# The wide self-attention of layer 1 makes its scores once: rows scaled on GpSimd, transposed on TensorE

**Profile.** How to read it: one execution, slowest core, us unless ns; L and a number is a source line. 1 busy time by engine, 2 the same in 40 slices (tenths; PEclk the granted TensorE clock), 3 DMA queues, 4 the chain that set the end, 5 groups by cost and what they waited for, 6 DMA issues and landing times. The chain is left out here.

```text
span 2083.9 us, 40685 instructions
## 1 busy us (share of the span) xinstructions
PE 1608.4 (77%) x15649; PEld 942.2 (45%) x15649; DVE 1129.1 (54%) x2346; ACT 921.3 (44%) x1908; POOL 690.1 (33%) x605
## 2 busy tenths in 40 slices
PE   5988973899998416878996697458888888889736
PEld 3654651333343416833555365323444444444525
DVE  2763754888783345478443475435555555554144
ACT  3644731677776122211552254224555555555204
POOL 1532541000000254546442000113455454555215
PEclk9997985899999657989998689658999999999857
DMA  4001014221210431200000000131122121211202
GB/s 115 2 1 31 2 31 106 43 38 34 43 29 2 144 126 57 56 0 0 2 1 1 0 2 17 38 96 32 33 53 53 33 49 37 56 32 24 81 12 58
DMA packets 61988, 81.72 MB, mean 39 GB/s; under 512 B 18944, under 2 KB 44712, under 8 KB 61032
## 3 DMA queue, kind: packets, MB, share of 16 engines
q1 hardware_dynamic: 59368, 74.16, 13.8%
q0 software_dynamic: 2432, 4.99, 1.0%
HBM read 45.00 MB, written 14.36 MB: 28 GB/s over the span
## 5 line engine op out<-in xcount | busy, mean ns | idle before, releaser
L1552 DVE TENSOR_REDUCE ta_mxp<-ps 128x1 f32<-128x401 f32 x512 | 264.4, 569 | 264.3 <-PE ps L1467 261.5
L1971 DVE TENSOR_REDUCE ac_mxp<-ps 128x2 f32<-128x802 f32 x256 | 239.6, 986 | 60.9 <-PE ps L1894 59.0
L1997 ACT ACTIVATE w<-ps 128x512 f32<-128x512 f32 (+1 forms) x416 | 215.1, 603 | 86.9 <-PE ps L1910 74.0
L1575 ACT ACTIVATE ta_prob<-ps 128x2048 f32<-128x2048 f32 (+1 forms) x112 | 196.6, 1755 | 120.6 <-PE ps L1507 120.6
L1894 PE MATMUL ps<-kflat,ac_qb 48*128 48x401 bf16 x512 | 111.1, 359 | 52.3 <-DMA kflat<-kd 27.5
L1028 POOL TENSOR_TENSOR a_prob<-a_prob,a_inv 128x512 f32<-128x512 f32 (+1 forms) x128 | 103.0, 826 | 128.2 <-DVE a_inv L970 128.2
L1503 PE MATMUL ps<-qxf,ta_k 32*128 32x256 f32 (+1 forms) x1664 | 133.6, 405 | 12.8 <-ACT ta_shiftT L1593 9.2
L1467 PE MATMUL ps<-ta_kb,ta_qb 96*128 96x401 bf16 x512 | 130.4, 354 | 12.9 <-DMA ta_kb<-ta_kh 12.1
L1639 POOL TENSOR_TENSOR yT<-ta_prob 128x1024 f32<-128x1024 f32 x40 | 94.0, 2350 | 138.1 <-ACT ta_prob L1575 117.0
L1910 PE MATMUL ps<-ac_qb,kflat 50*128 50x256 bf16 x768 | 122.8, 277 | 12.3 <-ACT w L1997 4.7
L1639 POOL TENSOR_TENSOR z<-ta_prob 128x1024 f32<-128x1024 f32 x40 | 94.1, 2353 | 107.1 <-ACT ta_prob L1575 87.4
(11 more groups left out here) (370 smaller groups left out, 3404.9 us busy)
## 6 DMA issues: line engine op xcount, KB each, us to landing
ta_kb<-ta_kh SPq DMA_DIRECT2D x128, 100.1 KB
ta_kb<-ta_kl SPq DMA_DIRECT2D x64, 100.1 KB
kflat<-kd SPq DMA_DIRECT2D x32, 150.1 KB
e_wi<-in_e_in SPq DMA_DIRECT2D x1, 4096.0 KB, 12.7
e_wd<-in_e_down SPq DMA_DIRECT2D x2, 2048.0 KB, 15.6
kd<-c_part SPq DMA_DIRECT2D x36, 100.0 KB, 2.3
w<-in_w SPq DMA_DIRECT2D x1, 3328.0 KB, 24.9
w<-in_ctxT SPq DMA_DIRECT2D x2, 1601.0 KB, 15.5
```

Of the source, the lines that this page charges most:

```text
L1552: v.tensor_reduce(mxp[:, qt * G + g, c:c + 1], k.ps[:, turns.bank(slot), 0:401], AX.X, ALU.max).then_inc(scores_read.s, 1)
L1575: a.activation(prob[0:rows, n % 3, :, 0:w], k.ps[0:rows, 2:6, 0:w], ACT.Exp, scale=scale).then_inc(exp_done.s, 1)
L1971: v.tensor_reduce(mxp[:, :, j // 4, j % 4], k.ps[:, 2 * (m % 2):2 * (m % 2) + 2, 0:401], AX.X, ALU.max).then_inc(scores_read.s, 1)
L1997: a.activation(prob[0:rows, slot(s, u), :], k.ps[0:rows, 4 + n % 3, :], ACT.Exp, scale=scale).then_inc(exp_done.s, 1)
```

**Old kernel.**

- time, median of 3 runs: 2088.05 us (2086.72 to 2090.9)
- the profiled execution: 2086.2 us, span 2083.9 us
- granted TensorE clock over the span: 0.867
- the wide attention, first to last of its instructions: 977.5 us (first plain score, L536) to 1114.7 us (last division, L653)
- its steady part, 983 to 1108 us: PE busy 124.29 of 125.00 us, DVE 50.93, ACT 68.42, POOL 59.76, granted clock 0.99
- the first causal attention (`stage_turned`), 60 to 125 us: PE busy 65.00 of 65.00 us, DVE 50.35, ACT 46.25, POOL 37.10, granted clock 1.00
- in `stage_turned`, one instruction each: exponential of 128x256: 0.473 us and 0.203 us for its sum, begun 0.46 us apart; copy of 128x384 on VectorE 0.554 us, on ScalarE 0.491 us; copy of 128x256 on VectorE 0.397 us; reciprocal 0.168 us; negated maxima 0.170 us

**Computes.**

```python
def _L1_attn_ref(x, w_qkv, w_fproj, b_fproj, w_out, b_out):
    DIM = 128; HEADS = 16; DIM_HEAD = 64
    b, n, _ = x.shape                      # 4, 256
    scale = DIM_HEAD ** (-0.5)
    q, k, v = jnp.split(x @ w_qkv.T, 3, axis=-1)
    q, k, v = (to_heads(q), to_heads(k), to_heads(v))      # b, 16, n, 64
    q = q * cos + rotate_half(q) * sin + fenc
    k = k * cos + rotate_half(k) * sin + fenc
    dots = jnp.einsum('bhid,bhjd->bhij', q, k) * scale
    attn = jax.nn.softmax(dots, axis=-1)
    out = jnp.einsum('bhij,bhjd->bhid', attn, v)
    out = out.transpose(0, 2, 1, 3).reshape(b, n, INNER)
    return out @ w_out.T + b_out
```

**Patch.**

`stage_wide` is removed, and the wide attention calls `stage_turned` with 64 rows and 64 columns to a head and no mask. For each of the 32 pairs of heads it makes the scores once, queries on the partitions. VectorE takes the maxima of all 1024 columns in one instruction and negates them, ScalarE takes four exponentials of 256 columns, with the maximum as bias and the row sum accumulated, VectorE takes the reciprocal of the sums, and GpSimd multiplies the rows by it, 512 columns for each head. TensorE transposes the eight 128x128 blocks (f32), ScalarE copies those of one head to SBUF and VectorE those of the other, 512 columns each, TensorE weighs the values, and VectorE copies the output (256 columns). In one turn TensorE does the scores of pair i, the transposes of pair i-3 and the output of pair i-4. The probabilities lie in the columns of `w1` whose weights the projection has used.

```diff
-def stage_wide(nc, k, name, scale, q, kk, vv, spare, out):
...
             with ExitStack() as c2:
                 q2, k2, v2 = (sb_in(c2, n, [P, 8, B * N]) for n in ("q2", "k2", "v2"))
                 stage_project_rotary(nc, k, w1, wf, q2, k2, v2)
-                stage_wide(nc, k, "a2", 64 ** -0.5, q2, k2, v2, sub(w1, W1, "q"), o2)
+                stage_turned(nc, k, "a2", 64, 64, 64 ** -0.5, None, q2, k2,
+                             lambda b, t, j, g: v2[:, 2 * b + t, j * P + g * 64:j * P + (g + 1) * 64], o2, w1)
             stage_output(nc, k, [o2], sub(w1, W1, "o"), row("out"))
```

More of the change, by code:

```diff
@@ L483, in stage_project_rotary @@
     act.passed(len(vunits))
-def stage_wide(nc, k, name, scale, q, kk, vv, spare, out):
[L489 to L629, removed]
-                    a.wait_ge(logged.s, logged.at(s + 1))
-                    a.activation(inv[:, s % 2, :], sums[:, s % 2, N:2 * N], ACT.Exp, scale=-1.0).then_inc(inverted.s, 1)
-                for s in range(-3, NS):
-                    if 0 <= s + 2 < NS:
-                        shift(s + 2)
-                    if s >= 0:
-                        results(s)
-                    if 0 <= s + 2 < NS:
-                        exponent(s + 2)
-            @block.gpsimd
-            def _(g_):
-                def add(s):
-                    g_.wait_ge(exp_done.s, exp_done.at(s + 1))
-                    if s > 1:
-                        g_.wait_ge(sums_used.s, sums_used.at(s - 1))
-                    g_.tensor_tensor(both[:, s % 2, :, :], prob[:, s % 3, :, 0, :], prob[:, s % 3, :, 1, :],
-                                     ALU.add).then_inc(added.s, 1)
-                def divide(s):
-                    g_.wait_ge(inverted.s, inverted.at(s + 1))
-                    g_.wait_ge(out_read.s, out_read.at(s + 1))
-                    g_.tensor_tensor(out[:, s * N:(s + 1) * N], sums[:, s % 2, 0:N], inv[:, s % 2, :],
-                                     ALU.mult).then_inc(divided.s, 1)
-                for s in range(NS):
-                    add(s)
-                    if s > 0:
-                        divide(s - 1)
-                divide(NS - 1)
-    for s_, n_ in ((scores, 2 * NS), (scores_read, 2 * NS), (negmax, NS), (shift_t, NS), (shift_in, NS), (st_ready, NS),
-                   (exp_done, NS), (probs_used, NS), (sums_used, NS), (out_read, NS), (logged, NS), (inverted, NS),
-                   (divided, NS), (added, NS), (vec, NS)):
-        s_.passed(n_)
```

**Outcome.** New time over old: 0.984, so faster.

The changed kernel takes 2058.98 us (median of 4 runs, 2054.63 to 2061.09) against 2089.48 us (median of 4, 2086.72 to 2092.56): 30.5 us less, ratio 0.984 with a 95% interval of 0.981 to 0.987. The profiled spans are 2052.8 and 2083.9 us.

A forecast was written before the change was run, and what follows sets the result against it. TensorE was taken to bound the wide attention before and after: 2088 us, less 32 x (4.03 - 3.06) = 31 us, plus 2 us for filling and draining, gives 2059 us, range 2051 to 2067 us.

The forecast's parts named there:

- TensorE bounds the old stage: In the old wide attention TensorE is the bound: busy 124.29 of 125 us, 4.03 us for a step of two heads.
- What is removed, 2.05 us a step: In each old step, sums, transposed scores with their shift, and turning of the maxima take 2.05 us of TensorE and go.
- What is added, eight transposes at 1.08 us: On TensorE, eight transposes are added per pair at 1.08 us, scaled from six taking 0.81 us in the causal attention.
- What is kept, scores 1.07 and output 0.91 us: On TensorE, plain scores (1.07 us) and output (0.91 us) stay in each step, part of the new 3.06 us period.
- No other engine binds: In the new stage VectorE 2.7, ScalarE 2.5, GpSimd 2.1 us and the 4.6 us two-pair loop lie behind TensorE's 3.06.
- Filling and draining, 2 us more: At the stage's ends: old cost some 8 us beyond 32 steps; a pair deeper with a longer chain, 2 us more.
- What lies outside the stage: Rest of the program around the wide attention: taken as unchanged, with no term in the sum.
- The way to end slower: GpSimd's scaling needs twice 1.04 us in its new pattern: period 4.16 us, kernel 2094 us; chance of slower 0.02.

**Why the prediction was right.**

The prediction was 2059 us in a range of 2051 to 2067 us, and the kernel took 2058.98 us. The main cause is the one it named: the wide attention is bound by TensorE before and after, and TensorE's work for two heads fell from 4.03 to 3.10 us, 32 times, which is 29.8 of the 30.5 us. That the forecast and the median agree to 0.02 us is luck: the four runs lie between 2054.63 and 2061.09 us, and terms that were off cancelled. The period came out 0.04 us too short in the forecast (1.3 us too much saved over 32 pairs), while filling and draining were put 3.5 us too high.

- **TensorE bounds the old stage.** Right. It was busy 124.29 of 125 us. Taking four small bf16 matmuls from each old step cut the period from 4.03 to 3.81 us with TensorE still full. Leaving out the transposed scores cut it to 3.19 us, far below the some 4 us that the chain over ScalarE and GpSimd adds up to, which rules that chain out as the bound.
- **What is removed, 2.05 us a step.** Right as a sum, read from the start of the sums to the next plain scores. The transposed scores are about 1.07 us of it, the matmuls that add the maxima 0.22, the sums over the partitions 0.53, the turning of the maxima 0.23. Runs bear out two of the four: without the matmuls that add the maxima the period fell by 0.22 us, without the transposed scores by 0.84 us with a new wait of 0.13 us in it. The sums and the turning are read from the timeline alone.
- **What is added, eight transposes at 1.08 us.** They take 1.02 us. The prediction scaled six at 0.81 us in proportion. With four of the transposes made twice in each pair the twelve took 1.46 us, so a transpose costs 0.11 us and some 0.15 us is fixed: six 0.81, eight 1.03, twelve 1.47.
- **What is kept, scores 1.07 and output 0.91 us.** This step was mis-sized: the output takes 1.02 us. Read from start to start, a piece's time includes its hand-over to the next, and the output is now followed by the scores and not by the sums, which have weights of the same shape. From the output's last pair of matmuls to the next piece it was 0.21 us before and is 0.31 us now, and TensorE's weight loads stand idle 0.38 us ahead of the scores, as they did ahead of the transposed scores in the old step. That the change of shape is the reason is read from these rows; no run varied it alone. Together with the transposes this makes 3.10 instead of 3.06 us, 1.3 us over 32 pairs.
- **No other engine binds.** Right, with little room. Moving VectorE's 0.42 us copy of the output to ScalarE left the stage at 106.25 us against 106.31. With half of the output matmuls left out the period fell to 2.82 us, although TensorE would need about 2.67 us (an estimate: the scores start 0.46 us behind the output's last pair of matmuls there, against 0.31 us where nothing is waited for). There VectorE and GpSimd hold each other up: GpSimd multiplies for 2.04 us, VectorE's negated maxima end only with it (0.67 instead of 0.17 us), and GpSimd waits 0.78 us for the copy and the reciprocal behind them. So the next bound is 0.28 us away and is this loop. The prediction added up each engine by itself (VectorE 2.7 us, GpSimd 2.1) and had no term for it.
- **Filling and draining, 2 us more.** The prediction added 2 us because the new stage is a pair deeper. This step failed: they went from 8.6 to 7.1 us, 1.5 us less and not 2 us more. While the stage fills, TensorE waits as long as before (2.44 us in all, 2.48 before): the scores of the first two pairs go ahead, and the next wait 1.78 us for ScalarE's exponentials, as the old ones waited 1.77 us for VectorE's maxima. The gain is in the drain, where its waits fell from 3.00 to 1.04 us. The old stage ended with a logarithm, an exponential and a division behind the last matmul, and the projection started 2.15 us after it; the new one ends with one copy, and it is 0.78 us.
- **What lies outside the stage.** Taken as unchanged. The output projection that follows took 14.53 instead of 16.16 us in the profiles. In the old one its first 6 us ran at a granted clock of 0.74 and 0.69, after TensorE had been busy 1.52 of the 4 us from 1111 to 1115; in the new one the clock was 1.00 throughout, after 2.46 of the 3 us from 1081 to 1084. But the old stage without its transposed scores had the same long wait of 2.15 us ahead of the projection, and that also took 14.53 us, so the cause of these 1.6 us stays open. The rest of the program took 1.7 us more in the profile after, which is inside its spread: between executions other stages moved the start of this one by up to 13.5 us.
- **The way to end slower.** The prediction feared that GpSimd's multiply takes twice as long in the new pattern, 4.16 us a pair, and put the kernel 6 us above the one before. It didn't come: the multiply takes 1.04 us as in the old pattern. Its price was about right: with each multiply done twice the period is 4.23 us and the kernel takes 2104.00 us against 2096.25 of the one before, measured together.

**What to carry to other kernels.**

Where one engine is busy all the time in a steady loop, the price of a rewrite is that engine's time per turn before and after, with the pieces read start to start in a stage where they run back to back, and then the same sum for every other engine to see how near the next bound is. Whether to make scores twice, so as to have them in both layouts, or to transpose them once is a sum over all that hangs on each layout. Here the second f32 scores and the transposes that replace them cost about the same (1.07 and 1.02 us), and the gain is what hung on the second layout: the matmuls that add the maxima, the turned maxima and the sums over the partitions. The gain needs GpSimd and VectorE to have room: with twice the scaling the new form is slower than the old. And two engines that each have room by themselves can still hold each other up, as VectorE and GpSimd did at 2.82 us.

**What the runs showed of the hardware.**

- VectorE's negation of the maxima (a multiply by a constant, four columns, SBUF to SBUF) took 0.17 us alone and up to 0.73 us while GpSimd multiplied, and ended with GpSimd's instruction: with the doubled scaling it ran from 1043.54 to 1044.27 us and GpSimd's from 1043.20 to 1044.24. Not every instruction is held up: the reciprocal of four columns, also from SBUF to SBUF, took 0.17 us wholly inside a multiply of GpSimd, and the reads of PSUM beside it (maxima 1.23 us, copy of 512 columns 0.69) did not lengthen either. The Trainium skill, page "SBUF — State Buffer", section "SBUF: two separate sides", says that the port pair that VectorE and GpSimd share is an exclusive lock: whichever of a GpSimd instruction and a VectorE instruction of certain kinds (in a 2-port mode, or with two SBUF inputs) starts first holds it for its whole length, and the other blocks. The rows agree for the negation. In the changed kernel GpSimd ends at 1034.81 us and the negation starts at 1034.95, so it just gets by.
- An f32 transpose of 128x128 has a record of 0.28 us, yet another one adds 0.11 us to the period. The Trainium skill, "TensorE: Matmul & The Clock Gate", section "Part 4: PE-mode transpose", gives about 275 ns for a bf16 one in a kernel; the length of the record agrees and the cost in a full queue is well below it. In the steady part, mixed with matmuls, the transposes did no harm to the clock: the granted clock was 1.00 with 1.02 of 3.10 us in transposes and with 1.46 of 3.54.
